# Reordering copies, loads and the last product in a one-core decoder block

## What was changed

Nothing that is computed changes; work moves in the lists of the engines. In the prologue, the norm total of the query weights moves behind two more matmuls. Before turn 0, ScalarE makes three (not six) high parts of the value weights ahead of the two value copies, and VectorE's splits of these weights move behind other work; the maximum over partitions for the third input runs earlier on GpSimd. Turn 1 becomes a copy of its own in SyncE's list, loads ctx ahead of the weight chunks, and ScalarE makes the probability copies ahead of the ctx squares and the first weight chunk. In turn 14, VectorE prepares the convolution weights ahead of a rope. In turn 15, VectorE takes the second mask and normalisation ahead of residual work and scales the feed-forward input later; the int8 transposes come between the two halves of the last output projection. The last down product runs column half by column half, and its addition, statistics, scaling and store are halved.

```diff
--- before.py
+++ after.py
@@ -406,3 +406,4 @@
 
-                if mode != "plain":
+                ctx_first = isinstance(b, int) and b == 1
+                if mode != "plain" and not ctx_first:
                     w_load(0)
@@ -420,2 +421,5 @@
                 sp.dma_start(ctx9[0:P - 1, 8:9], row[1:P, 0:1]).then_inc(ctx_loaded, 16)
+                if ctx_first:
+                    w_load(0)
+                    w_load(1)
 
@@ -473,3 +477,3 @@
 
-            turns(sp, turn)
+            turns(sp, turn, alone=2)
 
@@ -484,2 +488,8 @@
                     load_x1(i + 2)
+                if isinstance(i, int) and i == B - 1:
+                    for c in range(2):
+                        half = slice(c * HALF, (c + 1) * HALF)
+                        sp.wait_ge(out_ready, B + c)
+                        sp.dma_start(out[i][:, half], y[:, half]).then_inc(out_stored, 16)
+                    return
                 sp.wait_ge(out_ready, i + 1)
@@ -492,3 +502,3 @@
             turn2(B - 1, False)
-            sp.wait_ge(out_stored, 16 * B)
+            sp.wait_ge(out_stored, 16 * (B + 1))
 
@@ -577,2 +587,4 @@
                                 pe.wait_ge(w_in[m][h], 16)
+                            if m == 0 and bank == OB and t == 3:
+                                w_total(0)
                             for half in range(2):
@@ -588,4 +600,4 @@
                                 ins.then_inc(raw_used, 1)
-                        if m == 0 and bank == at and h % 2:
-                            w_total(h // 2)
+                        if m == 0 and bank == at and h == 3:
+                            w_total(1)
                     if m > 0 and h == 2 * m - 1:
@@ -656,5 +668,5 @@
                     pv(1)
+                    out_proj(b, 0, OB)
                     xq_T(0, 0)
-                    for c in range(2):
-                        out_proj(b, c, OB)
+                    out_proj(b, 1, OB)
                     return
@@ -735,3 +747,7 @@
                     pe.wait_ge(acc_free, i)
-                for t in range(IT):
+                def down(t, c):
+                    return nc.tensor.matmul(ps[:, AC + c], hT[:, t], down8[:, t, c * HALF:(c + 1) * HALF],
+                                            start=(t == 0), stop=(t == IT - 1))
+
+                def hT_wait(t):
                     if t in (0, 12):
@@ -740,7 +756,18 @@
                         apart(pe)
-                    if t == 19 and has_next:
+
+                if not has_next:
+                    for t in range(IT):
+                        hT_wait(t)
+                        ins = down(t, 0)
+                    ins.then_inc(acc_full, 1)
+                    for t in range(IT):
+                        ins = down(t, 1)
+                    ins.then_inc(acc_full, 1)
+                    return
+                for t in range(IT):
+                    hT_wait(t)
+                    if t == 19:
                         xq_T(i + 1, i * 4 + 4)
                     for c in range(2):
-                        ins = nc.tensor.matmul(ps[:, AC + c], hT[:, t], down8[:, t, c * HALF:(c + 1) * HALF],
-                                               start=(t == 0), stop=(t == IT - 1))
+                        ins = down(t, c)
                 ins.then_inc(acc_full, 1)
@@ -850,3 +877,3 @@
                         copy_bank(w, tr_pair(0, 0), qkT[:, w])
-                    for n in range(2 * KT + 6, 3 * KT + 1):
+                    for n in range(2 * KT + 4, 3 * KT + 1):
                         high_w(n)
@@ -869,5 +896,5 @@
                     abs_chunk(2)
-                    high_w(3 * KT + 4)
                     oT_high_part(1)
                     v_chunk(1, 0)
+                    high_w(3 * KT + 4)
                     high_w(3 * KT + 5)
@@ -894,5 +921,7 @@
                 exps(0)
-                if has_next:
+                late = isinstance(b, int) and b == 1
+                if has_next and not late:
                     ctx_square()
-                abs_chunk(0)
+                if not late:
+                    abs_chunk(0)
                 first_cut = isinstance(b, int) and b == PASS
@@ -905,5 +934,6 @@
                     sign_chunk(0)
+                if late:
+                    ctx_square()
+                    abs_chunk(0)
                 exps(1)
-                if not has_next:
-                    round_x(0)
                 abs_chunk(1)
@@ -925,2 +955,3 @@
                 if not has_next:
+                    round_x(0)
                     ctx_square()
@@ -959,3 +990,3 @@
             square(4 * KT - 1)
-            for n in range(2 * KT, 2 * KT + 6):
+            for n in range(2 * KT, 2 * KT + 3):
                 high_w(n)
@@ -963,2 +994,3 @@
             v_chunk(0, 1)
+            high_w(2 * KT + 3)
             turns(act, turn, alone=2)
@@ -1125,5 +1157,8 @@
 
-            def scale_x(norms):
+            def norm_x(norms):
 
                 st.wait(st.done(norm_out(x2n, norms)))
+
+            def scale_x():
+
                 scale_steps(x2n, xscale[:, 0:1])
@@ -1237,12 +1272,13 @@
                     normalise(0)
+                    mask_max(1)
                     dve.wait_ge(xres_loaded, b * 16)
                     residual_half(b - 1, 0, OB, xres, undo_out[:, 0:1])
-                    mask_max(1)
-                    scale_x(1)
-                    s = residual_half(b - 1, 1, OB, xres, undo_out[:, 0:1])
                     normalise(1)
-                    integers_x(0)
+                    s = residual_half(b - 1, 1, OB, xres, undo_out[:, 0:1])
                     oT_low_part(0)
-                    first_norm(b - 1, xres, s)
+                    norm_x(1)
                     oT_low_part(1)
+                    scale_x()
+                    integers_x(0)
+                    first_norm(b - 1, xres, s)
                     xqT_out(0)
@@ -1258,7 +1294,9 @@
                     rope(1, 0)
-                    split_w(2, range(6, KT))
-                    w_factors(3)
+                    split_w(2, range(3, 4))
                     x_maximum(2)
+                    split_w(2, range(4, 6))
                     rope(1, 1)
                     mask_max(0)
+                    split_w(2, range(6, KT))
+                    w_factors(3)
                     st.wait(st.done(nc.vector.tensor_tensor(wboth[:, 1:2], wnorm[:, 2, 3:4], wnorm[:, 3, 3:4], ALU.mult)))
@@ -1266,4 +1304,4 @@
                     st.wait(st.done(nc.vector.tensor_tensor(undo[:, 0, 1:2], xfit[:, 7:8], wboth[:, 1:2], ALU.mult)))
-                    split_w(3, range(1))
                     normalise(0)
+                    split_w(3, range(1))
                     mask_max(1)
@@ -1312,2 +1350,5 @@
                 normalise(1)
+                if prelude:
+                    dve.wait_ge(pj_full[0], pj_uses(b + 1, 2) + 1)
+                    convw_factors()
                 rope(b + 1, 2)
@@ -1333,3 +1374,2 @@
                     conv_low_part(0, 2)
-                    convw_factors()
                     ctx_dots()
@@ -1424,3 +1464,3 @@
                                                            in1=wboth[:, 0:1], op0=ALU.mult, op1=ALU.mult)))
-            split_w(2, range(6))
+            split_w(2, range(3))
             turns(dve, turn, st, DVE_TURN)
@@ -1467,5 +1507,22 @@
                 if has_next:
-                    scale_x(i * 2 + 2)
+                    norm_x(i * 2 + 2)
+                    scale_x()
                     integers_x(i + 1)
                     xqT_out(i * 4 + 4)
+                if not has_next:
+                    dve.wait_ge(out_stored, i * 16)
+                    dve.wait_ge(x2_copied, i + 1)
+                    for c in range(2):
+                        half = slice(c * HALF, (c + 1) * HALF)
+                        dve.wait_ge(acc_full, B + c)
+                        st.wait(st.done(nc.vector.scalar_tensor_tensor(out=y[:, half], in0=ps[:, AC + c], scalar=hscale[:, 1:2],
+                                                                       in1=x2c[:, half], op0=ALU.mult, op1=ALU.add)))
+                        s = st.done(nc.vector.bn_stats(stats2[:, c], y[:, half]))
+                    st.wait(s)
+                    apart(dve)
+                    st.wait(st.done(nc.vector.bn_aggr(mv2[:], stats2[:].rearrange("p a b -> p (a b)"))))
+                    nc.vector.tensor_scalar(rstd2[:, 0:1], mv2[:, 1:2], EPS_LN, None, ALU.add).then_inc(var2_ready, 1)
+                    for c in range(2):
+                        norm_out(y[:, c * HALF:(c + 1) * HALF], 2 * B).then_inc(out_ready, 1)
+                    return
                 dve.wait_ge(acc_full, i + 1)
@@ -1478,3 +1535,3 @@
                 norm_sums(y)
-                norm_out(y[:], i * 2 + 3 if has_next else 2 * B).then_inc(out_ready, 1)
+                norm_out(y[:], i * 2 + 3).then_inc(out_ready, 1)
 
@@ -1549,5 +1606,6 @@
                         nc.gpsimd.partition_all_reduce(cfit[:, 1:2], cfit[:, 0:1], P, RMAX).then_inc(conv_max_all, 1)
```

(24 more changed lines are left out.)

## What the kernel has to compute

```python
x = _layernorm(x + _L0_attn_ref(x, w_q, w_k, w_v, w_out))
x = _layernorm(x + _L0_xattn_ref(x, ctx, weight))      # weight (128, 128, 3)
x = _layernorm(x + _L0_ffn_ref(x, w_gate, w_up, w_down))

def _L0_attn_ref(hidden_states, w_q, w_k, w_v, w_out):
    q, k, v = (hidden_states @ w.T for w in (w_q, w_k, w_v))   # rope on q and k
    scores = where(causal, q @ k.T, -1e9) / sqrt(64)
    return softmax(scores) @ v @ w_out.T

def _L0_xattn_ref(feature, embedding, weight):
    # att: cosine similarity of each column of embedding with its left
    # neighbour, itself and its right neighbour
    return einsum('bit,oi->bot', unfold3(feature) * att, w_flat)

def _L0_ffn_ref(x, w_gate, w_up, w_down):
    # _bitlinear: round(x * 127 / max|x|) times round(w / mean|w|) in -1..1
    return _bitlinear(silu(_bitlinear(x, w_gate)) * _bitlinear(x, w_up), w_down)
```

## The kernel as it stood

| | before |
|---|---|
| median of 3 runs | 1426.09 us |
| profiled execution, its own time | 1426.73 us |
| its span | 1424.9 us |
| TensorE matmul busy | 1372.1 us (96%) |
| VectorE busy | 1058.5 us (74%) |
| ScalarE busy | 619.9 us (44%) |
| GpSimd busy | 233.0 us (16%) |
| mean granted TensorE clock | 0.992 |

### Profiler output for the unedited kernel

The page is one execution under the profiler, slowest core; times in us unless marked ns, Lnnn a source line. Parts: engine busy times, 40 slices in busy tenths (PEclk is TensorE's granted clock), DMA queues, the critical chain, the costliest instruction groups (busy, mean ns, idle before and its releaser), DMA issues. The chain is left out here.

```text
span 1424.9 us, 23252 instructions
## 1 busy us (share of the span) xinstructions
PE 1372.1 (96%) x7560; PEld 690.4 (48%) x7560; DVE 1058.5 (74%) x1843; ACT 619.9 (44%) x1209; POOL 233.0 (16%) x270
## 2 busy tenths in 40 slices
PE   8899999999999999999999989999999999999996
PEld 3444545555545554554555444444444444444443
DVE  5986455446577777877777678888888888888884
ACT  7876464455445545545554442222222222222221
POOL 0312113121131222222122220000000000000000
PEclk9999999999999999999999999999999999999998
DMA  9515453535334453453534582222222222222200
GB/s 372 220 60 180 131 188 139 170 131 183 137 123 163 146 177 126 147 168 109 174 139 135 139 286 75 75 74 74 74 74 74 74 74 74 74 77 80 78 15 15
DMA packets 63733, 178.92 MB, mean 126 GB/s; under 512 B 15393, under 2 KB 26833, under 8 KB 63697
## 3 DMA queue, kind: packets, MB, share of 16 engines
q1 hardware_dynamic: 63696, 178.48, 38.2%
HBM read 153.02 MB, written 25.43 MB: 125 GB/s over the span
## 5 line engine op out<-in xcount | busy, mean ns | idle before, releaser
L511 PE MATMUL ps<-weights,xT 128*128 128x512 f16 x2112 | 475.0, 382 | 4.8 <-ACT v L775 3.9
L511 PEld LDWEIGHTS ps<-weights,xT 128*128 128x128 f16 x2112 | 205.1, 98 | 242.5 <-issue 14.9
L716 PE MATMUL ps<-weights 128*128 128x512 fp8e4 (+1 forms) x1536 | 300.0, 357 | 0.0
L716 PEld LDWEIGHTS ps<-weights 128*128 128x128 bf16 x1536 | 146.9, 98 | 154.8
L511 PE MATMUL ps<-weights 128*128 128x512 f16 x768 | 168.9, 379 | 2.9 <-ACT v L779 1.6
L971 ACT ACTIVATE weights<-ps,xscale 128x512 f32<-128x512 f32 x96 | 61.7, 643 | 251.6 <-PE ps L716 251.6
L744 PE MATMUL ps<-weights 128*128 128x512 fp8e4 x704 | 157.2, 379 | 0.0
L831 ACT ACTIVATE prob<-prob,negmax,undo 128x128 f32<-128x128 f32 x256 | 122.7, 482 | 9.8 <-DVE negmax L1185 9.8
L511 PEld LDWEIGHTS ps<-weights 128*128 128x128 f16 x768 | 74.8, 98 | 93.8 <-ACT v L779 2.1
L1520 POOL TENSOR_TENSOR rstd<-rstd,expo 128x1 f32<-128x1 f32 x32 | 17.8, 557 | 535.4 <-DVE rstd L1082 535.4
L744 PEld LDWEIGHTS ps<-weights 128*128 128x128 bf16 x704 | 67.7, 98 | 75.8 <-issue 0.3
(11 more groups left out here) (160 smaller groups left out, 1804.8 us busy)
## 6 DMA issues: line engine op xcount, KB each, us to landing
wch<-w_ffn SPq DMA_DIRECT2D x96, 688.0 KB, 4.3
wch<-sim_scratch SPq DMA_DIRECT2D x96, 128.0 KB
ternary_scratch<-tern SPq DMA_DIRECT2D x48, 172.0 KB, 1.9
ctx<-ctx SPq DMA_DIRECT2D x16, 512.0 KB
wo_raw<-x_scratch SPq DMA_DIRECT2D x16, 512.0 KB, 3.4
out<-k SPq DMA_DIRECT2D x16, 512.0 KB, 2.7
x_in<-xT_in SPq DMA_DIRECT2D x15, 512.0 KB, 7.0
weights<-x SPq DMA_DIRECT2D x15, 512.0 KB, 10.5
```

The costliest lines, as they stand in the source:

```text
L511: ins = nc.tensor.matmul(ps[:, bank], partsT[:, a, t], weights[:, t, w, half * HALF:(half + 1) * HALF], start=(t == 0 and a + w == 0), sto ...
L716: ins = nc.tensor.matmul(ps[:, 2 * w + a, 0:n], xqT[:, t], w8m[:, t, at:at + n], start=(t == 0), stop=(t == KT - 1))
```

## Expected

TensorE was taken to bound the kernel, busy 1372.1 of 1424.9 us. Terms 5.0 + 3.9 + 3.3 + 1.2 = 13.4 us gave 1412.7, shaded to 1413.5 us for waits that reappear; range 1408.5 to 1419.5.

## Timing with the edit

The kernel needs nearly the same time, 0.21% less.

The changed kernel takes 1424.58 us (median of 12 runs, 1421.67 to 1427.16) against 1427.54 us before, measured in the same sessions: the ratio is 0.9979, with a 95% interval of 0.9970 to 0.9989. That is a gain of 3.0 us (1.6 to 4.3), a quarter of the 12.6 us forecast, and 1424.58 lies above the range given. The profiled execution has a span of 1422.9 us and took 1424.75 us.

What follows compares the result with a forecast made beforehand.

Steps and rivals of the forecast that it cites:

- turn 0: Early value copies remove 3.9 us TensorE idle and 2.6 us slow clock; VectorE's weight split takes back 2.7: net -5.0 us.
- turn 1: Removes TensorE's 2.2 us idle behind the late probability copy and 1.7 us of slow clock after it: -3.9 us.
- the last two turns: Earlier convolution factors win about 1.6 us, reordered softmax 2.7; moved int8 transposes no longer fill a 1.0 us wait: net -3.3.
- the end: After the last matmul, halving the addition, statistics, scaling and store by columns leaves less work: -1.2 us.
- moved norm total: End of the prologue, near 20 us: moving the query weights' norm total gains about 1.2 us, counted within turn 0.
- the bound that was named: Last ternary load lands 1.7 us before the gate product and moves about 1.7 us forward; hardly more can be kept.

Runs made afterwards that it cites:

- four variants: The changed kernel with turn 0 put back (1420.47 us), value splits and output factors early (1419.48), only output factors early (1422.09), or GpSimd's maximum back (1424.16).

## Afterwards

### Why the prediction was wrong in size, and what the change does

The forecast was 1413.5 us, 12.6 us faster, with a sum of 13.4: 5.0 in turn 0, 3.9 in turn 1, 3.3 in the last two turns, 1.2 at the end. The kernel became 3.0 us faster.

**The step that failed is turn 0.** The forecast read two things from that turn: TensorE idle for 3.9 us behind the value copies, and 2.6 us lost to the half clock after it. It took off both and 1.2 us more for a moved norm total, gave 2.7 back to VectorE's weight splits "whose total work is unchanged", and had no term for what on other engines stood behind the work that was moved back. In fact the wait for the copies fell only to 2.73 us and the first product, slowed by the half clock, from 7.92 to 7.03 us (5.34 at full clock), which is 2.1 us and not 6.5; and the stretch became 6.9 us longer in the traces (117.18 to 124.06 us up to turn 1's first product).

**The main cause of the outcome:** in turn 0 the last two value splits and the output factors were put behind the first masks in VectorE's list. ScalarE's next instruction, which makes the first high part of the output weights, needs them, so ScalarE waited 6.46 us, and the copy of queries and keys, four instructions further down ScalarE's list, came at 88.03 instead of 80.83 us. TensorE stood 5.82 us in front of the second scores, then ran at a clock of 0.50, then waited 2.64 and 1.67 us for probabilities. This was shown by moving them. With these splits and factors put ahead of the masks again (all value splits directly behind the first rope, the early value copies kept), the hole was gone, turn 1 began at 118.95 instead of 124.06, and the kernel took 1419.48 us, a ratio of 0.9934 (0.9912 to 0.9955) to before, where the whole change has 0.9979. With the factors alone put ahead, ScalarE still waited 5.16 us for the first of the splits. With GpSimd's maximum put back, the hole stayed at 5.83 us.

**The value copies were not worth their wait.** The forecast took a wait of TensorE, and the slow clock after it, for time of the kernel. Two comparisons speak against that. In two executions of the unchanged kernel TensorE waited 3.94 and 6.21 us for the copies, and turn 1 started at 117.18 and 117.23 us. And where VectorE's prologue ran alike (GpSimd's first root, for the norm of the query weights, at 24.26 and 24.34 us), late copies at 70.96 us (only the norm total moved) had turn 1 start at 118.66, early ones at 67.19 us (the whole change, with all value splits early) at 118.95. With early copies TensorE met a 3.34 us wait for VectorE's rope one product later, and the output product waited in both for a weight split, at 110.75 and 111.04 us. VectorE was busy for 41.6 of 46.3 us there. That its work sets this stretch is read from these traces; a kernel with less of it was not run. None of the kernels with the moved norm total or the early copies started turn 1 before 118.66 us. The wait itself shrank only to 2.73 us, because ScalarE's third high part still waits for VectorE's first value split, which starts at 65.19 us.

**The norm total** was forecast at 1.2 us. Alone, it gave a ratio of 0.9996 (0.9980 to 1.0012), which neither shows nor excludes 1.2 us. In the trace TensorE ended the prologue's products earlier (the last norm total at 63.06 us instead of 65.20 and 64.22 in the two traces of before), but then waited 1.36 us until GpSimd's rope addition had ended and 6.58 us for the value copies, which follow VectorE, and turn 1 started at 118.66 us, not earlier. As far as the traces show, it is the same error again.

**Turn 1 went as forecast.** Forecast 3.9; the stretch from its first product to its output product fell from 42.42 to 38.44 us, 3.98. It is 38.44 or 38.45 in all five traces with the change, whenever the turn starts. Not all of it is certain: in the kernel with only the norm total moved, whose turn 1 is unchanged but starts 1.4 us later, the wait was 1.27 instead of 2.21 us, no slow clock followed, and the stretch took 39.79. The gain is 1.3 to 4.0 us, as the old turn happened to run.

**The last two turns** were forecast at 3.3; the first trace of before and that of the changed kernel differ by 2.2, the means of all traces by 4.3. The wait of 1.81 us ahead of the convolution, forecast at 1.6, went (the time from the turn's first transpose to the convolution is 1.06 instead of 2.84 us, in both traces of before 2.84). The wait for probabilities fell by 2.15 of the 2.69 us forecast, and the price of the moved int8 transposes was the 1.0 us forecast: the wait for the attention low part is 1.47 us instead of 0.44. From convolution to gate product: 38.14 and 39.24 us in the two traces of before, 37.06 after. Two things blurred the sum. The half of the last output projection behind that wait takes 6.81 us in the changed kernel and 5.35 in three of its variants, by the clock: 0.78 over 6.8 us against 1.00. And the bound that was named, the last ternary load, did bite in two of these three, where TensorE came to it earlier in the turn: the gate product waited for the ternary weights 0.31 us with GpSimd's maximum put back, and 0.76 us with only the output factors put ahead of the masks:

```profile
853.94 6.42 PE L728 MATMUL ps<-weights 128*128 128x512 fp8e4 x29 [0.76 <-DMA weights<-ternary_scratch]
```

The load itself was issued 1.5 to 3.0 us earlier within the turn, where 1.7 had been forecast. The convolution weights moved into turn 14 fell, in the changed kernel's trace, on a moment when GpSimd multiplied: VectorE's low part took 2.59 us instead of 0.62, and TensorE waited 1.36 us for the rope behind it. Whether that cost anything is not shown: the same wait is 0.74 and 1.77 us in the two traces of before and 0.47 to 0.99 in the four variants.

**The end gained more than forecast, and the match of this pair of traces is luck.** From the last down product to the end of the span: 17.26 us instead of 18.47, 1.2 as forecast. But what follows the last matmul, which is all that the forecast spoke of, fell by 1.9 us: 8.6 in all three traces without the change there, 6.6 to 6.7 in all five with it. The 44 matmuls took 10.55 instead of 9.85 us, at a mean clock of 0.91 instead of 0.98, and that varies on both sides (9.85 to 10.45 us without the change, 9.88 to 10.65 with it).

**All but turn 0 together** can be checked: with turn 0 and the end of the prologue put back as they were, the kernel took 1420.47 us, a ratio of 0.9936 (0.9914 to 0.9958). That is 9 us (6 to 12), where the forecast for these parts, with the norm total, was 9.6. The traces add up to the same: between the mean of the three traces without these moves (the unchanged kernel twice, the norm total alone) and the mean of the five with them, turn 1 gained 3.1 us, the stretch to the convolution 2.0, that to the gate product 2.3 and the end 1.6, together 9.0. The whole change keeps 3.0 because its turn 0 costs about 6 us in the medians (0.9979 against 0.9936) and 5.1 us at turn 1's start in the traces. Turns 2 to 13, which nothing touches, took 614.20, 614.62 and 616.13 us in the three traces without the change in turn 1, 612.93 in the changed kernel and 611.68 to 617.15 in its four variants, so the span of a single trace is uncertain by more than the net gain; the sizes above rest on shorter stretches and on the medians.

### What to carry to other kernels

When work is moved back in an engine's list, follow the engines that wait for it: list, for each moved item, the first instruction elsewhere that needs it and what stands behind that one. A wait of the busiest engine is worth its length only if no other engine sets the next wait; here, with VectorE busy 90% of the stretch, copies that came 3.8 us earlier did not start the next turn earlier. And the releaser that the profile names may be only the last of several: test by moving it alone before believing it.

### What the runs showed of the hardware

The same wait is not followed by the same clock. The first half of the last output projection, 24 matmuls, follows a wait of 1.47 us in all five kernels with this order; in two it took 6.81 and 6.90 us, in three 5.35 us. In the slow case the weight loads of single matmuls follow each other every 0.43 us:

```profile
841.66 0.15 PEld L521 LDWEIGHTS ps<-weights 128*128 128x128 f16 x1 [0.28 <-issue]
842.09 0.15 PEld L521 LDWEIGHTS ps<-weights 128*128 128x128 f16 x1 [0.28 <-issue]
```

The Trainium skill, "TensorE: Matmul & The Clock Gate", section "Wait — 56ns, not 53.3ns?", gives 426.7 ns from start to start for 512 columns at the low clock and 215.7 ns at the high one; the trace agrees with both: 0.43 us here, and in turn 1, at full clock, 24 matmuls start at 144.95 us and what follows them at 150.14, which is 0.216 us each.

One VectorE operation took four times as long in the one trace where it ran beside a GpSimd product. The low part of the convolution weights, alone and beside a GpSimd product:

```profile
815.33 0.62 DVE L1099 SCALAR_TENSOR_TENSOR weights<-tern,cfit,weights 128x384 f16<-128x384 f32 x1
```

```profile
800.00 2.59 DVE L1131 SCALAR_TENSOR_TENSOR weights<-tern,cfit,weights 128x384 f16<-128x384 f32 x1
```

```profile
799.72 2.46 POOL L1615 TENSOR_TENSOR sq<-ctx 128x1024 f32<-128x1024 f32 x1
```

The first is of before, the other two of after. It ended 0.4 us after the product did; in four variants it took 0.62 us at another moment. That the overlap is the cause was not tested.

GpSimd's first root starts 1.6 us (before; 3.9 in the second trace of the same kernel) to 5.4 us (turn 0 put back) after its input is ready, at a time when the DMA engines are full (share 1.01 to 1.03, 406 to 415 GB/s between 20 and 26 us), and shows no wait but "issue". VectorE's prologue moves with it: the first rope starts at 40.91 us with the root at 22.25, and at 43.44 with the root at 24.79. What holds it was not found.
